# Reordering the per-tile work of a normalise, project and quantise stage on four engines

## The edit

In `qkv3` the order of the work on three engines is changed, and the number of `keep_busy` matmuls in each TensorE iteration goes from 3 to 5. TensorE and ScalarE take the turned keys before the turned queries; ScalarE makes the second key cast between the two query placements. VectorE takes the norm and the statistics of later tiles right after the bias, and adds the bias to value tiles 2i and 2i+1 in iteration i, between the first key step and the first residual step, where it took 2i-2 and 2i-1 after the bias before; `widest` moves from iterations 2, 4, 6, 8 to 1, 3, 5, 7 and from ahead of the first residual step to behind it.

```diff
--- before.py
+++ after.py
@@ -2437,13 +2437,13 @@
 
             act.wait_ge(s["padded"], 1)
             for i in range(-2, B + 1):
+                at(turned_k, i - 1)
                 at(turned_q, i - 1)
-                at(turned_k, i - 1)
                 if 0 <= i < B:
                     cast_k(i, 0, "kq", "k_hi")
                     place_q(i, 0)
+                    cast_k(i, 1, "k_r1", "k_mid")
                     place_q(i, 1)
-                    cast_k(i, 1, "k_r1", "k_mid")
                     cast_k(i, 2, "k_r2", "k_lo")
                 at(turned_x, i + 2)
 
@@ -2522,23 +2522,21 @@
 
             stats(0)
             for i in range(-2, B):
-                if i < 0:
-                    norm(i + 2)
-                    stats(i + 3)
-                    continue
-                bias(i)
-                at(values, 2 * i - 2)
-                at(values, 2 * i - 1)
-                quantise(i)
-                key_values(i)
+                at(bias, i)
+                at(norm, i + 2)
                 at(stats, i + 3)
-                if i in (2, 4, 6, 8):
-                    widest(i // 2 - 1)
-                rest(i, 0, "k_hi", "k_r1")
-                at(norm, i + 2)
+                at(quantise, i)
+                at(key_values, i)
+                at(values, 2 * i)
+                at(values, 2 * i + 1)
+                if i >= 0:
+                    rest(i, 0, "k_hi", "k_r1")
+                if i in (1, 3, 5, 7):
+                    widest(i // 2)
                 if i == 9:
                     value_steps()
-                rest(i, 1, "k_mid", "k_r2")
+                if i >= 0:
+                    rest(i, 1, "k_mid", "k_r2")
 
         @block.tensor
         def _(pe):
@@ -2591,9 +2589,9 @@
                 if 1 <= i <= B:
                     if i >= 3:
                         pe.wait_ge(s["qT"], 2 * i - 4)
-                    keep_busy(nc, k, 2 * ((i - 1) % 2), 3)
+                    keep_busy(nc, k, 2 * ((i - 1) % 2), 5)
+                at(turn_k, i - 1)
                 at(turn_q, i - 1)
-                at(turn_k, i - 1)
                 at(queries_keys, i + 1)
                 at(values, 2 * i)
                 at(values, 2 * i + 1)
```

## The computation

```python
    def _L3_xattn_ref(x, cond, Wq, bq, Wkv, bkv, Wp, bp):
        import jax, jax.numpy as jnp
        import numpy as np
        D_MODEL = 256
        NUM_HEADS = 16
        HEAD_DIM = D_MODEL // NUM_HEADS

        def _fq_sym(x, axis):
            s = jnp.max(jnp.abs(x), axis=axis, keepdims=True) / 127.0
            s = jnp.maximum(s, 1e-08)
            q = jnp.clip(jnp.round(x / s), -127.0, 127.0) * s
            return x + jax.lax.stop_gradient(q - x)

        def _fq_unsigned(x, axis):
            s = jnp.max(x, axis=axis, keepdims=True) / 255.0
            s = jnp.maximum(s, 1e-08)
            q = jnp.clip(jnp.round(x / s), 0.0, 255.0) * s
            return x + jax.lax.stop_gradient(q - x)
        B, N, C = x.shape
        H, hd = (NUM_HEADS, HEAD_DIM)
        q = (x @ Wq + bq).reshape(1, B * N, H, hd)
        kv = (cond @ Wkv + bkv).reshape(1, -1, 2, H, hd)
        k, v = (kv[:, :, 0], kv[:, :, 1])
        scale = 1.0 / np.sqrt(hd).astype(np.float32)
        q = jnp.transpose(q * scale, (0, 2, 1, 3))
        k = jnp.transpose(k, (0, 2, 1, 3))
        v = jnp.transpose(v, (0, 2, 1, 3))
        q = _fq_sym(q, axis=-1)
        k = _fq_sym(k, axis=-1)
        v = _fq_sym(v, axis=2)
        attn = jnp.einsum('bhqd,bhkd->bhqk', q, k)
        attn = jax.nn.softmax(attn.astype(jnp.float32), axis=-1)
        attn = _fq_unsigned(attn, axis=-1)
        out = jnp.einsum('bhqk,bhkd->bhqd', attn, v)
        out = jnp.transpose(out, (0, 2, 1, 3)).reshape(B, N, C)
        return out @ Wp + bp
    ...
    x = x + _L3_xattn_ref(_layernorm(x, axis=-1), ctx_2048, L3_xattn_Wq, L3_xattn_bq, L3_xattn_Wkv, L3_xattn_bkv, L3_xattn_Wp, L3_xattn_bp)
    x = x + _L3_ffn_ref(_layernorm(x, axis=-1), L3_ffn_gate_w, L3_ffn_expert_gate, L3_ffn_expert_up, L3_ffn_expert_down, L3_ffn_shared_gate, L3_ffn_shared_up, L3_ffn_shared_down)
    return x
```

## Where the time went without the edit

| what | value |
|---|---|
| median of 3 executions | 2654.49 us (2654.1 to 2654.93) |
| the profiled execution's own time | 2654.1 us |
| its span in the trace | 2652.3 us |
| stage of the change in the trace | about 1508 to 1626 us |
| busy in 1508 to 1626 us: TensorE, VectorE, ScalarE, GpSimd | 89.74, 103.44, 60.38, 38.77 us |
| granted TensorE clock in that stretch | 0.90 of full speed |
| TensorE's wait for normalised rows (`norm`), 1520 to 1618 us | 20.9 us in 11 waits |

### One profiled run, no edit

How to read it: one execution, slowest core, us unless ns; L and a number is a source line. 1 busy time by engine, 2 the same in 40 slices (tenths; PEclk the granted TensorE clock), 3 DMA queues, 4 the chain that set the end, 5 groups by cost and what they waited for, 6 DMA issues and landing times. The chain is left out here.

```text
span 2652.3 us, 49487 instructions
## 1 busy us (share of the span) xinstructions
PE 2367.5 (89%) x18482; PEld 1589.7 (60%) x18482; DVE 1799.5 (68%) x4468; ACT 1552.9 (59%) x2793; POOL 607.5 (23%) x658
## 2 busy tenths in 40 slices
PE   6977999999999978779879877999999999899998
PEld 4745666666566654357656664555555555566666
DVE  6857676775434338866567697999999999632321
ACT  4644666665333326634434357999999999522222
POOL 2214344332222113332133114111111111121111
PEclk9989999999999989989989998999999999899999
DMA  4120000000200021021010133766767676400000
GB/s 151 43 91 5 13 9 9 19 5 7 86 24 24 9 91 52 17 83 39 20 46 26 58 119 123 120 114 118 121 115 125 114 120 113 77 16 13 20 5 12
DMA packets 318716, 157.24 MB, mean 59 GB/s; under 512 B 265216, under 2 KB 314384, under 8 KB 317456
## 3 DMA queue, kind: packets, MB, share of 16 engines
q1 hardware_dynamic: 318480, 154.09, 25.2%
HBM read 66.48 MB, written 23.07 MB: 34 GB/s over the span
## 5 line engine op out<-in xcount | busy, mean ns | idle before, releaser
L2738 DVE CUSTOM_DVE_ANT_0 arena<-psum,attend_zero,queries_step 128x1024 f32<-128x1024 f32 x512 | 633.9, 1281 | 16.4 <-PE psum L2787 11.7
L2714 ACT ACTIVATE attend_ex<-arena,attend_mx 128x2048 uint16<-128x2048 f32 x256 | 512.8, 2003 | 11.4 <-issue 9.8
L1515 PE MATMUL psum<-arena,moe_tokT 128*128 128x512 f32 (+2 forms) x896 | 361.4, 548 | 3.1 <-DVE moe_h L1402 3.0
L2787 PE MATMUL psum<-keys_turned,queries_ahead 96*128 96x512 bf16 x1024 | 309.1, 383 | 2.1 <-PEq L2285 1.1
L2812 PEld LDWEIGHTS psum<-values,attend_pw 128*128 128x128 f16 x4096 | 175.4, 96 | 136.8 <-issue 20.8
L1402 DVE TENSOR_TENSOR moe_h<-moe_sg,psum 128x512 f32<-128x512 f32 (+1 forms) x112 | 69.9, 625 | 265.8 <-PE psum L1515 259.0
L1515 PEld LDWEIGHTS psum<-arena,moe_tokT 128*128 128x128 f32 x896 | 166.3, 192 | 139.4 <-issue 121.0
L1249 ACT ACTIVATE moe_sg<-psum 128x512 f32<-128x512 f32 (+1 forms) x112 | 61.4, 548 | 292.4 <-PE psum L1515 288.1
L2699 POOL TENSOR_SCALAR attend_mx<-attend_mx 128x1 f32<-128x1 f32 x256 | 75.2, 294 | 586.3 <-DVE attend_mx L2738 586.3
L2797 PE MATMUL psum<-ident_b,attend_ex 128*128 128x128 bf16 x2128 | 166.4, 222 | 46.5 <-ACT attend_ex L2714 26.8
L2797 PEld LDWEIGHTS psum<-ident_b,attend_ex 128*128 128x128 bf16 x2128 | 123.3, 98 | 123.3 <-ACT attend_ex L2714 116.4
(11 more groups left out here) (452 smaller groups left out, 4635.1 us busy)
## 6 DMA issues: line engine op xcount, KB each, us to landing
residual<-stored_rows SPq DMA_DIRECT2D x48, 128.0 KB, 1.7
queries_turned<-queries_rows SPq DMA_DIRECT2D x16, 384.0 KB, 3.3
queries_ahead<-queries_turned SPq DMA_DIRECT2D x16, 384.0 KB, 4.3
arena<-in_moe SPq DMA_DIRECT2D x1, 5704.0 KB, 18.1
arena<-in_gqa SPq DMA_DIRECT2D x1, 5440.0 KB, 16.7
arena<-in_moe SPq DMA_DIRECT2D x1, 4360.0 KB, 13.7
xatt_ct<-in_ctx_T SPq DMA_DIRECT2D x32, 128.0 KB, 2.2
residual<-stored_rows SPq DMA_DIRECT2D x16, 256.0 KB, 2.1
```

The lines of the kernel that those rows point to most:

```text
L1515: last = nc.tensor.matmul(bank[:, q % 2, 0:size], tokT[:, i % 2, j, ic], wt[:, ic, at:at + size], start=ic == 0, stop=ic == DC - 1)
L2714: nc.scalar.activation(ex[:, u % ER:u % ER + 2], kept[:, u % KR:u % KR + 2], ACT.Exp, bias=mx[:, t % 2, h, 2:3], scale=-1.0, accum_out=sum ...
L2738: nc.vector.tensor_tensor_reduce(kept[:, u % KR], S[:, u % 2], zero[:].to_broadcast([P, UK]), steps[:, t, h:h + 1], 3.0e38, ALU.add, ALU.m ...
L2787: last = nc.tensor.matmul(S[:, u % 2, b * 512:(b + 1) * 512], qt[:, t % 2, h * P:(h + 1) * P], KT[:, c:c + 4, h // 2], start=True, stop=True)
```

## Expected

VectorE sets the pace of the roughly 115 us stage, and a loop over the values would bound its value tiles. Value tiles +12 us, later tiles +5, end +1.5 sum to +18.5 us: 2673 us, range 2664 to 2684.

## Timing with the edit

Run time went up by 0.61%.

The changed kernel took 2671.24 us (median; 2667.95 to 2674.13) against 2654.93 us on the same chip: ratio 1.0061, 95% interval 1.0047 to 1.0077. That is 16.3 us slower. The profiled execution took 2669.46 us, with a span of 2667.7 us in the trace.

What follows compares the result with a forecast made beforehand.

Steps and rivals of the forecast that it cites:

- the two added filler matmuls: On TensorE: two more filler matmuls, about 0.2 us each, fit into its new idle time.
- The loop over the values: In tiles with values: last residual step round to the next through the value adds takes about 7.8 us, not 6.2.
- The four wide tiles: Value tiles in which VectorE's wide maximum falls: about 9.5 us, not 8.1; four tiles at +1.35 us each.
- The later tiles: Tiles without values: two cast round trips lie open, 0.9 us each in five or six tiles, +5 us.
- The end of the stage: After the last tiles: queries are turned after the last keys and then copied, +1.5 us.
- the earlier norm: Norm moved forward on VectorE: removes TensorE's wait for it, but that wait was off the path.
- The strongest other case: TensorE keeps full clock and delivers values before VectorE asks; then about 2650 us; chance of faster 0.03.

## Looking back

### Why the prediction was right

**The cause.** The kernel became 16.3 us slower (2654.93 to 2671.24 us) because of the new order on VectorE, which set the pace of this stage already. With VectorE's order alone put back, and the new order of keys and queries and the two added filler matmuls kept, the kernel took 2657.3 us, 1.0007 of the kernel before (0.9997 to 1.0016). The order on TensorE adds to it only together with VectorE's: with the queries placed and turned first again and VectorE's new order kept, the kernel took 2664.1 us, 1.0033 of the kernel before, so some 7 us of the loss need both.

**The loop over the values.** The forecast said that adding the biases of value tiles 2i and 2i+1 in their own iteration closes a loop: last residual step, key cast, turned keys and queries, the next tile's sums, value matmuls, value adds, residual step. It put the loop at 7.8 us against 6.2 before. The trace has it at 7.56 us, with a wait of 1.0 us for the value matmuls in each such tile. Moving these adds alone, on the kernel before, made it 17 us slower (2671.9 us); part of that is TensorE at half clock: three of its plain tiles took 8.85 to 10.37 us, the longest with a granted clock of 0.72 (1529 to 1540 us). With the norm and the statistics put back into the gaps the tile stayed at 7.56 us and the wait only grew to 1.19 us. Part of the size was luck. The loop was set 0.24 us too long in a plain tile. The four wide tiles were to grow by 1.35 us each, 5.4 together, and grew by 3.0: the forecast took 8.1 us as their length before, which only the first of them had, while the others took 8.42 to 8.84. Against that, one tile at half clock took 2.9 us more than its like, which was not forecast. So the first nine tiles cost 11.2 us where 12 were forecast, and without that tile it would have been 8.3.

**The second bound, in the tiles with values.** A bare cast round trip is VectorE's wait for a cast on ScalarE with no other work in the gap. The forecast counted one of them inside the loop, spoke of two only for the later tiles, and took the loop as the one bound of the earlier ones. With the value adds put back alone, a plain tile took 7.04 us, not 6.2: behind the first key step and between the residual steps VectorE waits twice for ScalarE, 0.47 us each, because norm and statistics no longer fill these gaps. That bound lies 0.5 us below the loop and doesn't show while the loop binds. It doesn't change the forecast sum, but undoing one part alone (norm and statistics, or the value adds) gives 6.4 or 6.6 us of the stage's 17.9, and undoing both gives 17.4. In neither of the first two traces did a tile run at half clock as in the changed kernel, so up to 2.9 us of the 6.4 and of the 6.6 is that tile. The whole kernel took 2667.2 us, 2666.0 us and 2657.3 us.

**The later tiles.** Forecast were two bare round trips in five or six tiles, +5 us. Measured were +5.7 us from tile 9 to tile 14, but made up otherwise. The round trips are there (0.47 us before each residual step), but they brought 3.0 us and not 5: such waits were 2.2 us in these tiles before and 5.2 after, as the last tiles had no norm or statistics left to fill the gaps before the change either. Another 3.0 us are one wait in tile 10: VectorE takes the norm of tile 12 at once behind the bias, and GpSimd, which makes its reciprocal root, starts that root 8.9 us after the start of its reduction over the partitions. Before, the norm came late in the iteration and that time was hidden. With norm and statistics back in the gaps these tiles took 41.5 us, against 46.1 changed and 40.4 before. In the other kernels that take the norm early this wait was 0.6, 1.9 and 2.0 us. The number was nearly right by luck: one term was too large and one was missing.

**The end of the stage.** Forecast +1.5 us, as the last queries are turned behind the last keys and then copied. Measured +1.0 us in the changed kernel, and +1.4 us in the one that differs from the kernel before only in that order, in ScalarE's second cast and in the filler. With the queries placed and turned first and all else as changed, the end took 9.45 us in place of 11.52.

**Filler and norm.** The forecast held the two added filler matmuls to be free, and the earlier norm to bring nothing. Three filler matmuls in place of five left the kernel at 2674.0 us, no faster than with five. They are free only where TensorE waits: with norm and statistics back in the gaps, the late normalised rows and the five filler matmuls held up the key turn by 0.35 us in a wide tile. TensorE's wait for the normalised rows, 20.9 us before, vanished and was replaced by 23.6 us of waiting for the last key cast.

**The strongest other case** in the forecast was that TensorE would deliver the values before VectorE asks for them. It was ruled out by the dependence: the value matmuls stand in TensorE's queue behind the turning of the keys, and these wait for the last cast of the tile before. How long the loop is depends on what stands between: with the queries turned ahead of the keys, in the time in which TensorE waits for that cast, the plain tile took 6.67 us and the kernel 2664.1 us.

### What to carry to other kernels

Before moving a consumer nearer to its producer in a software pipeline, walk once round: if the producer waits, by queue order, for something that the consumer's engine does behind it, the slack of one iteration was what kept the loop open, and the tile then costs the sum of the whole circle (here 7.56 us for 6.2 us of work). Independent work of other tiles between two steps that wait for another engine's answer is worth the wait that it hides (0.47 us each here), though it looks movable. When undoing one part of a change gives back little, undo two together before ruling either out: the time is the larger of several bounds, not their sum.

### What the runs showed of the hardware

- **TensorE's clock.** In the changed kernel TensorE waited 2.92 us ahead of one tile and ran it with a granted clock of 1.00 (1542 to 1551 us), and 2.93 us ahead of another and ran its matmuls at half (0.62 over 1559 to 1568 us, both levels within): 16 transposes took 1.91 us there, not 1.06. Full and half are 2.4 and 1.2 GHz. A wait of the same length was thus followed by either level, and where TensorE is in the loop half clock cost 2.9 us in this tile, and 2.8 and 1.6 us in two tiles of the kernel with three filler matmuls. The Trainium skill, in "TensorE: Matmul & The Clock Gate", section "What's actually happening", names these two states, half rate and full rate, and ties them to how busy the engine has been; the two durations agree with two levels.
- **GpSimd behind a reduction over the partitions.** Its next instruction began 7.77 us after the 1.09 us of the reduction in the records, and about 6 us of such time stood ahead of it as well. It was much the same in the kernel before (6.94 us), but hidden. What GpSimd does then the profile doesn't show.
- **VectorE beside GpSimd.** While GpSimd was rounding the values, a VectorE subtraction or product of 128x256 took up to 0.94 us in place of 0.42, and the norm 0.82 in place of 0.41. The Trainium skill, in "GPSIMD Engine Reference", section "Specifications", says that GpSimd shares its SBUF interfaces with VectorE, with contention where a VectorE instruction has two SBUF inputs or runs in a two-port mode; the two-input product at 0.94 us agrees.
